# Layer 2's second attention as one program with masked maxima on VectorE, and a new order of products in layer 3

## What was changed

Layer 2's first norm, the root-mean-square norm, the parts, the attention, the projection and the sum become one program, `layer2_heads`, by the helpers of layer 3; it runs ahead of the dilated attention. In its maxima the mask is added by VectorE in the reduction itself (`tensor_tensor_reduce`). In `attention`, and so in layer 3 too, the products of r = 0 and r = 1 are planned next to each other, for maxima and for scores, the values of a step are no longer cut in two halves, and the times of values and copies are worked out in `Timetable`.

```diff
     def __init__(self, mode, start, max_fixed, max_column, step_fixed, step_column, loaded, lead=6.0, lag=1):
...
             for use in unit_maxima(mode, s):
-                self.small.append((a, len(self.small), "max", n, use))
-                a += max_fixed + max_column * sum(x[4] for x in use)
+                length = max_fixed + max_column * sum(x[4] for x in use)
+                self.small.append((a - 0.9 * length * use[0][0], len(self.small), "max", n, use))
+                a += length
...
+        for g, (when, n, k, _, length) in enumerate(self.steps):
+            due = when + length + 0.3 + 4 * lag * self.beat
+            if g + lag < total:
+                due = min(due, self.steps[g + lag][0] + 0.575 * self.steps[g + lag][4])
+            if g:
+                due = max(due, self.values[-1] + 0.01)
+            if k == 0 and n:
+                self.copy.append(self.values[-1] + 0.6)
+                due = max(due, self.copy[-1] + 0.6)
+            self.values.append(due)
...
# attention, maxima on VectorE
+                if masked_maxima and mask is not None:
+                    for col, (_, _, _, _, nk, mask, part) in zip((0, 2 * P), use):
...
+                        ins = ve.tensor_tensor_reduce(masked_out[i % 2][:, 0:nk], bank[:, col:col + nk], kit.mask_row[:, 4 * P - nk:4 * P] if mode == "causal" else
+                                                      kit.mask_qk[:, mask[0]:mask[0] + nk], 1.0, -3.0e38, ALU.add, ALU.max,
+                                                      mpart[n % 2][:, c + col // (2 * P), part:part + 1])
...
# attention, steps on TensorE
-            for i, (p, r) in enumerate(SLOT_HEADS if hw == 1 else [(p, r) for p in range(2) for r in range(2)]):
-                yield when + beat * (i if hw == 1 else 2 * p)
...
-                if hw == 1 and g >= 1 and not alone and i in (1, 2):
-                    yield when + beat * (i + 0.45)
-                    values(g - 1, i - 1)
...
+            for i, r in enumerate((1, 0) if hw == 1 else (0, 1)):
+                if hw == 1:
+                    if e + i >= nst:
+                        pe.wait_ge(probs_ready, e + i - nst + 1)
+                    bank = st[(e + i) % nst][:, c0:c0 + w]
...
+                yield i
...
+        todo = [(when + length * (0.5 * p), 0, g, p) for g, (when, _, _, _, length) in enumerate(times.steps) for p in range(2)]
+        todo += [(when, 1, g, 0) for g, when in enumerate(times.values)]
...
+            for i in scores(g, p, e):
+                if i == 0:
+                    yield when + 0.025 * times.steps[g][4]
...
+def layer2_heads(nc, kit, a, m):
...
+        xn, xr = norm(nc, ctx, lanes, "n2", kit, m.x, m.xn, bank[0:5], 0, scratch, again=(m.g, gain, gain_in, True))
+        q_stored, q_done = parts(nc, ctx, lanes, "f2q", m.g, xr, wq, qkv_in, None, P, PARTS_Q, kit.q2_dram, bank[0:2], 32, False, rope_q, first=xr(3))
+        k_stored, k_done = parts(nc, ctx, lanes, "f2k", m.g, xr, wk, qkv_in, None, 32, PARTS_K, kit.k4_dram, bank[2:4], 33, True, rope_k, first=xr(3))
+        v_ready = token_values(nc, lanes, "f2v", m.g, xr, wv, qkv_in, None, 4, v9, bank[4:6], 34, first=xr(3))
+        times = Timetable("causal", 54, 0.07, 1 / 960, 0.3, 1.7 / SL, 3.0, 7.0)
...
+        heads_ready = attention(nc, ctx, lanes, "f2a", "causal", E8 ** -0.5, kit.q2_dram, kit.k4_dram, parts_stored, True, v9, v_ready, out_tok, kit,
+                                times, bank[0:3], bank[3], bank[4:8], scratch, first=(q_done, k_done, v_ready(1)), masked_maxima=True)
...
+                    ve.tensor_tensor(m.g[:, part], ps[:, :], m.xn[:, part], ALU.add).then_inc(taken, 1)
...
+        heads_out(nc, ctx, lanes, "f2p", kit, out_tok, heads_ready, wo, wo_in, bank[0:2], when, added, first=heads_ready(3))
...
 def layer2_ffn(nc, kit, a, m):
-    layer_norm(nc, "f2n1", kit, m.xn, m.g, a["f2_g1"], rms=True)
...
-        joint(nc, inputs)
-        attend(nc, "f2a", "causal", E8 ** -0.5, kit.q_dram, kit.k4_dram, v_all, 1, out_all, kit)
-        normalise(nc, "f2d", kit, out_all)
-        alone(nc, project, "f2p", [([(g, g) for g in range(4)], 0, None, P, m.g, False)], [heads_of(out_all, g) for g in range(4)],
-                a["f2_wo"], a["c_zero_col"])
-    add_to(nc, "f2x", m.g, m.xn, m.g)
```

More of the change, by code:

```diff
@@ L1525, in __init__ @@
             for k, step in enumerate(unit_steps(mode, s)):
[L1526 to L1531, removed]
+                length = step_fixed + step_column * step[2]
+                self.steps.append((b, n, k, step, length))
+                b += length
+            unit_end.append(b)
+        self.values, self.copy = [], []
+        total = len(self.steps)
+        for g, (when, n, k, _, length) in enumerate(self.steps):
[8 more added lines that the diff above has]
+            self.values.append(due)
+        self.copy.append(self.values[-1] + 0.6)
         for n in range(len(UNITS)):
@@ L1535, in __init__ @@
         self.small.sort(key=lambda x: x[:2])
-        self.end = self.unit_end[-1] + 5.0
+        self.end = self.copy[-1] + 4.5
 def attention(nc, ctx, lanes, tag, mode, scale, q_dram, k_dram, stored, shared_keys, v9, v_ready, out_tok, kit, times,
-              st, ps_o, ps_s, scratch, extra=0.0, first=()):
+              st, ps_o, ps_s, scratch, extra=0.0, first=(), masked_maxima=False):
     hw = 4 if mode == "window" else 2 if len(st[0].shape) == 3 else 1
-    nst, ns = len(st), len(ps_s)
+    nst, ns, ring = len(st), len(ps_s), times.lag + 1
     blocks = GH // hw
@@ L1553, in attention @@
     kst = [sb(f"kst{i}", [P, heads, N], BF16) for i in range(SLOTS)]
-    prob = [scratch[i][:, 0:4 * width].rearrange("p (r h n) -> p r h n", r=2, h=2) for i in range(2)]
+    prob = [scratch[i][:, 0:4 * width].rearrange("p (r h n) -> p r h n", r=2, h=2) for i in range(times.lag + 1)]
     mpart = [sb(f"mpart{i}", [P, 16, 2]) for i in range(2)]
@@ L1559, in attention @@
     rec = [sb(f"rec{i}", [P, 4, GH]) for i in range(2)]
+    masked_out = [sb(f"masked_out{i}", [P, SL]) for i in range(2)] if masked_maxima else None
     ones_set, staged = [sem(f"ones_set{i}") for i in range(SLOTS)], [sem(f"staged{i}") for i in range(SLOTS)]
@@ L1566, in attention @@
     first_step, past_step = {}, {}
-    for g, (_, n, _, _) in enumerate(times.steps):
+    for g, (_, n, _, _, _) in enumerate(times.steps):
         first_step.setdefault(n, g)
@@ L1620, in products @@
                                kst[u % SLOTS][half, 0 if shared_keys else p, k0:k0 + nk],
-                               start=True, stop=mask is None, skip_group_check=True)
+                               start=True, stop=not mask_too, skip_group_check=True)
                 if mask_too:
@@ L1655, in _ @@
                     pe.wait_ge(staged[u % SLOTS], 64 * (u // SLOTS + 1))
-                masked = use[0][5] is not None
+                masked = use[0][5] is not None and not masked_maxima
                 then = times.small[i + 1] if i + 1 < len(times.small) else None
@@ L1715, in _, with values @@
         total = len(times.steps)
-        def values(g, half=None):
-            _, n, k, (kt, off, w, mask) = times.steps[g]
+        def values(g):
+            _, n, k, (kt, off, w, mask), _ = times.steps[g]
             u, s = UNITS[n]
@@ L1721, in values @@
             c0 = 0 if mode == "window" else off
[L1722 to L1728, removed]
+            if k == 0:
+                if n:
+                    pe.wait_ge(o_copied, n)
+                pe.wait_ge(*v_ready(b))
+            pe.wait_ge(probs_ready, (g + 1) * blocks)
             for r in range(2):
@@ L1733, in values @@
                     at = ((b * 8 + kt) * kh_all + head) * 9
[L1734 to L1739, removed]
+                    mm = pe.matmul(ps_o[32 * j:32 * j + 32, off:off + w], v9[:, at:at + 32], prob[g % ring][:, r, p, c0:c0 + w],
+                                   start=k == 0, stop=g + 1 == past_step[n], skip_group_check=True)
@@ L1740, in _, with scores @@
+            mm.then_inc(probs_used, 1)
+        def scores(g, p, e):
+            _, n, k, (kt, off, w, mask), _ = times.steps[g]
             u, s = UNITS[n]
             c0 = 0 if mode == "window" else off
[L1742 to L1749, removed]
@@ L1750, in _ @@
-            for i, (p, r) in enumerate(SLOT_HEADS if hw == 1 else [(p, r) for p in range(2) for r in range(2)]):
-                yield when + beat * (i if hw == 1 else 2 * p)
-                if hw == 1 or (r == 0 and (hw == 2 or p == 0)):
-                    if e >= nst:
+            banks = []
+            for i, r in enumerate((1, 0) if hw == 1 else (0, 1)):
[3 more added lines that the diff above has]
+                    bank = st[(e + i) % nst][:, c0:c0 + w]
+                else:
+                    if i == 0 and e >= nst and (hw == 2 or p == 0):
@@ L1754, in _ @@
                         pe.wait_ge(probs_ready, e - nst + 1)
-                if hw == 1:
-                    bank = st[e % nst][:, c0:c0 + w]
-                else:
```

(74 more changed lines are left out.)

58 lines of the change are left out of this document (42 added, 16 removed).

## The computation

```python
# layer 2, feed-forward part: 2 sequences of 1024 tokens as the kernel runs it, 16 heads of 8, 4 key heads
x = x + _attention(_rmsnorm(x, g1), wq, wk, wv, wo)
x = x + _moe(_rmsnorm(x, g2), gate, w1, w2, w3)
# _attention, inside:
q = q * cos + _rotate_half(q) * sin
k = k * cos + _rotate_half(k) * sin
scores = jnp.einsum('bhqd,bhkd->bhqk', q, k) / jnp.sqrt(jnp.float32(HEAD_DIM))
causal = jnp.tril(jnp.ones((S, S), dtype=bool))
scores = jnp.where(causal, scores, -jnp.inf)
attn = jax.nn.softmax(scores, axis=-1)
out = jnp.einsum('bhqk,bhkd->bhqd', attn, v)
return out.transpose(0, 2, 1, 3).reshape(B, S, D) @ wo
# layer 3: the same without mask and rotation, 16 key heads, out @ Wu.T + bu
```

## Where the time went without the edit

| stretch | us from the start of the span | length |
|---|---|---|
| layer 2's first norm | 1729.8 to 1750.2 | 20 |
| dilated attention (unchanged) | 1755 to 1990 | 235 |
| second attention: norm, parts, loads | 1990 to 2073 | 83 |
| second attention: `attend` | 2073 to 2500 | 427 |
| second attention: division, projection, sum | 2500 to 2546 | 46 |
| layer 2's experts (unchanged) | 2546 to 2743 | 197 |
| layer 3: opening, to its first maxima | 2743 to 2803 | 60 |
| layer 3: steps | 2841 to 3291 | 450 |
| the whole span (the execution took 3310.18) | 0 to 3308.4 | 3308.4 |

### One profiled run, no edit

The page is one execution under the profiler, slowest core; times in us unless marked ns, Lnnn a source line. Parts: engine busy times, 40 slices in busy tenths (PEclk is TensorE's granted clock), DMA queues, the critical chain, the costliest instruction groups (busy, mean ns, idle before and its releaser), DMA issues. The chain is left out here.

```text
span 3308.4 us, 47208 instructions
## 1 busy us (share of the span) xinstructions
PE 2658.8 (80%) x17562; PEld 1329.6 (40%) x17562; DVE 1772.4 (54%) x2901; ACT 1099.3 (33%) x1684; POOL 575.9 (17%) x447
## 2 busy tenths in 40 slices
PE   5599858888994888788445775799997794999998
PEld 3244434433443777777332222232234342233332
DVE  4333345533443777777315764664453355788783
ACT  2022220123331323333233101243342122577776
POOL 0400024100000343434320660200000000111111
PEclk8577779988996989989776886696688796799999
DMA  2412200002102000000120001200000104122210
GB/s 71 99 34 48 49 8 1 4 20 73 50 30 64 2 2 2 3 2 2 64 64 15 0 0 57 40 17 17 9 16 12 61 20 134 41 59 49 59 39 26
DMA packets 60204, 112.82 MB, mean 34 GB/s; under 512 B 14286, under 2 KB 28523, under 8 KB 55787
## 3 DMA queue, kind: packets, MB, share of 16 engines
q1 hardware_dynamic: 57236, 100.62, 11.9%
q0 software_dynamic: 2144, 6.94, 0.6%
q10 hardware_dynamic: 608, 2.18, 0.2%
HBM read 79.42 MB, written 22.00 MB: 31 GB/s over the span
## 5 line engine op out<-in xcount | busy, mean ns | idle before, releaser
L1701 DVE TENSOR_REDUCE l3a_mpart<-l_bank 128x1 f32<-128x512 f32 x512 | 339.5, 688 | 100.0 <-PE l_bank L1619 97.5
L1818 ACT ACTIVATE l_scratch<-l_bank 128x512 f32<-128x512 f32 x512 | 292.7, 599 | 129.3 <-PE l_bank L1762 129.3
L1290 DVE TENSOR_REDUCE f2a_mpart<-f2a_s 128x1 f32<-128x512 f32 (+3 forms) x432 | 225.7, 555 | 182.2 <-PE f2a_s L1182 115.9
L1279 ACT ACTIVATE f2a_prob<-f2a_st 128x1024 f32<-128x1024 f32 (+1 forms) x192 | 150.2, 809 | 211.4 <-PE f2a_st L1236 140.9
L1619 PE MATMUL l_bank<-l3a_kst,l3a_qst 48*128 48x512 bf16 x512 | 184.4, 406 | 28.1 <-DMA l3a_kst<-k_parts 24.9
L783 DVE TENSOR_TENSOR f_hidden<-f_hidden,f_gate 128x512 f32<-128x512 f32 x176 | 121.8, 692 | 145.5 <-ACT f_hidden L760 143.9
L744 PE MATMUL f_pso<-f_hidden,f_w 128*128 128x512 f32 x352 | 179.2, 594 | 3.3 <-DVE f_hidden L783 3.3
L1762 PE MATMUL l_bank<-l3a_qst,l3a_kst 50*128 50x512 bf16 x512 | 178.2, 388 | 1.4 <-ACT l_scratch L1818 1.0
L1179 PE MATMUL f2a_s<-f2a_kst,f2a_qst 48*128 48x512 bf16 (+3 forms) x432 | 159.7, 408 | 23.3 <-DMA f2a_val<-f_v 23.3
L1734 PE MATMUL l_bank<-l_scratch,l_v 128*32 128x256 f32 x2040 | 164.2, 394 | 0.7 <-ACT l_scratch L1818 0.7
L2303 POOL TENSOR_TENSOR mixer_out<-mixer_out,f_gate 128x512 f32<-128x512 f32 x64 | 81.1, 1267 | 442.6 <-ACT mixer_out L2293 442.6
(11 more groups left out here) (552 smaller groups left out, 5255.0 us busy)
## 6 DMA issues: line engine op xcount, KB each, us to landing
f_gate<-gate_rows SPq DMA_DIRECT2D x64, 256.0 KB, 3.7
f_gate<-gate_rows SPq DMA_DIRECT2D x12, 1024.0 KB, 7.2
l0a_val<-l_v SPq DMA_DIRECT2D x12, 512.0 KB, 7.6
l0a_qst<-q_parts SPq DMA_DIRECT2D x12, 384.0 KB, 5.2
l0a_kst<-k_parts SPq DMA_DIRECT2D x12, 384.0 KB, 7.0
f2a_qst<-q_parts SPq DMA_DIRECT2D x12, 384.0 KB, 4.6
f_w<-in_f_w_dram SPq DMA_DIRECT2D x16, 256.0 KB, 2.8
q_parts<-l0q_part SPq DMA_DIRECT2D x6, 512.0 KB, 3.4
```

Source lines behind the costliest of these rows:

```text
L1279: ac.activation(prob[k % 2][:, blk * hw:(blk + 1) * hw, c0:c0 + w], ps_st[e % 2][:, :, c0:c0 + w], ACT.Exp, scale=scale).then_inc(probs_re ...
L1290: return ve.tensor_reduce(mpart[:, i, part:part + 1], ps_s[bank][:, 0:nk], AX.X, ALU.max)
L1701: ins = ve.tensor_reduce(mpart[n % 2][:, c, part:part + 1], bank[:, 0:nk], AX.X, ALU.max)
L1818: ac.activation(prob[g % 2][:, SLOT_HEADS[i][1], SLOT_HEADS[i][0], c0:c0 + w], st[e % nst][:, c0:c0 + w], ACT.Exp, scale=scale).then_inc(p ...
```

## Measured

Faster: a run takes 3.8% less time than it did.

The changed kernel takes 3155.93 us (median of 4 runs, 3151.74 to 3166.64); the kernel before took 3310.78 us in the 4 runs that go with them (3269.76 to 3329.18). The ratio is 0.9619, with a 95% interval of 0.9544 to 0.9695. The gain of 155 us is a little over half of the 271 us that were forecast.

The account below looks back on a forecast made before the run. VectorE was to bound layer 2's attention and waits for two score banks layer 3's steps. From 3326 us, 225 us in layer 2 and 45 us in layer 3 came off: about 3055 us, between 2985 and 3130.

Parts of the forecast that it names:

- 225 us saved in layer 2's second attention: Layer 2's first norm and expert attention as one program: 360 us against some 585 us.
- TensorE was the bound before, and its work fell: Layer 2's 427 us attention: TensorE busy 396 us at clock 0.75; masks leave it, two heads' products run at once.
- VectorE should become the bound: Layer 2's attention: with masks off TensorE, head products paired and token transposes overlapped, VectorE sets the time, 255 us.
- 255 us from the first to the last maximum: Layer 2's attention: 226 us for 384 reductions, plus some 30 us for turning columns, dividing and gaps.
- VectorE's whole term: Layer 2's maxima on VectorE: reductions at 226 us plus turning, dividing and gaps, 255 us together.
- Turning, dividing and the rest: VectorE in layer 2's attention: turning columns, dividing and gaps, about 2 us for each of 16 units, some 30 us.
- the strongest way to fail: Half clock and doubled masked reductions in layer 2, bank stalls in layer 3: near 3330 us; within 2% 0.03, slower 0.01.
- 30 us behind the last maximum: End of layer 2's attention program: the last unit's steps and the projection, about 30 us.
- The opening, forecast at 75 us: Layer 2's program before its maxima: both norms, parts and loads, about 75 us.
- a step of 3.15 us in layer 3, 45 us saved: Layer 3's 128 steps: adjacent pairs and values in one go cut each from 3.5 to about 3.15 us.

## Afterwards

### Why the prediction was right about the direction and wrong about the size

The forecast was 3055 us with a range of 2985 to 3130, from 225 us saved in layer 2's second attention and 45 us in layer 3. Measured were 3155.93 us, a ratio of 0.9619 (0.9544 to 0.9695). The profiled execution shows 168 us saved in layer 2, nothing in layer 3, and 12 us lost in unchanged code ahead of both.

**The main cause of the gain** is layer 2's second attention, which went from 582.8 us, first norm included, to 414.4 us. Of these 168 us, 115 fell in the stretch from the first to the last maximum: TensorE's busy time times its granted clock, its work in us at full clock, went from 294 to 217 us there, at nearly the same clock (0.75 and 0.78). The other 54 us fell in what lies around it, the norms, loads and projection, which took 171 us as separate programs and 117 us in the new one.

A part of the work simply went away: 432 reductions before are nine groups of 48, since the old loop found the maxima of its first group once more at its end and did not use them, and the new program makes eight groups, 384. By the rows of the kernel before, a ninth of the 159.0 and 73.7 us of products and masks is 26 us of TensorE's busy time, or an estimated 19 us of work.

No single ingredient carries the rest. With the new program kept, but its masks back on TensorE and its two array halves planned apart, that part took 502.5 us and its stretch of maxima 374 us: about 80 us of the gain come with the one program, its planned streams and its banks, and about 88 us with the two ingredients together. Each of these two alone is enough, as masks back on TensorE alone gave 292 us in the stretch of maxima, and halves apart alone 296 us, beside 297 us. With both undone and one bank less each for scores and for maxima, that part took 583.7 us in its profile and the kernel 0.9976 of the time before (0.994 to 1.0012). How much the joining is worth without the spare banks is not told apart further: this last run has fewer score banks than the kernel before had.

**Right: TensorE was the bound before, and its work fell.** The masks were a smaller part of it than the forecast's words suggest: put back on TensorE, they brought its work from 217 to 241 us, 24 of the 77 us that it had lost; the ninth group is an estimated 19 of them.

**Wrong: "VectorE should become the bound", with 255 us from the first to the last maximum.** The stretch took 297 us, with VectorE busy for 207 us and TensorE for 278 us, at a mean granted clock of 0.78. One reduction was priced well, as the masked one costs what a plain one does (681 and 685 ns at 512 columns), but VectorE's whole term was 48 us too high. The forecast took the new program's 384 reductions to cover the columns of the 432 before; they cover fewer, as the ninth, unused group is gone, and took 197 us in place of 226. Turning, dividing and the rest added some 10 us of work in place of 30. What was left out was a sum for TensorE at the clock that it is granted. Its 217 us of work are more than VectorE's 207 even at full clock, and at 0.78 they are 278 us. The profile before showed 0.75 in this very stage; the forecast quoted it for the kernel before and set no time for TensorE in the new one. It did name a half clock through this attention as the strongest way to fail, together with a masked reduction of twice the price and stalls on two banks in layer 3: the first came for some 130 of the 297 us, the second not at all, and the stalls came too.

Two runs show that the amount of work alone does not decide here. With a part of TensorE's work taken away (products of probabilities and values over half of the columns), the stretch grew from 297 to 312 us, as the clock fell to 0.54. With VectorE's reductions over half of their columns it fell to 269 us, while TensorE's work stayed at 217 us, as the clock rose to 0.87. Some 11 to 14 us of the miss went away when the exponentials were halved, which frees the score banks sooner.

**Wrong, and smaller: 30 us behind the last maximum.** The last unit's steps and the projection took 45 us. The opening, forecast at 75 us, took 73.

The Trainium skill ("TensorE: Matmul & The Clock Gate", section "What's actually happening") says that TensorE's clock gate is set by how busy the array has been, and that activity releases the throttle. By that rule a stage that keeps TensorE busy should run at full clock. Layer 3 agrees with it, at 0.99 with TensorE busy 97%. Layer 2's stretch does not: with the value products cut to half of their columns TensorE was busy 97% of 312 us at a clock of 0.54. The measurement decides: busy time as the profile counts it does not tell the clock here.

**Wrong: a step of 3.15 us in layer 3, 45 us saved.** The mechanism that was forecast is there: half-array products next to each other, and the values in one go, bring a step without waits for banks from 3.38 to 3.13 us, and with the halves planned apart in the new order a unit takes 30.7 us in place of 28.1. But layer 3 has only two score banks. With both score products of a pair sent at once, TensorE comes to the second bank before ScalarE has read it, and waits in its queue, with all that stands behind. This happens in every second step (3.55 us), because every second step an expert's activation of 0.68 us stands between the exponentials on ScalarE. TensorE's waits for these banks, as its weight loads show them, went from about 9 us before to 58 us. With that activation cut to 32 columns most units took 26.9 us in place of 28.1, and with half exponentials 26.6 us; with a third score bank, taken from the maxima, 26.9 us, and layer 3 got 17 us shorter. The forecast named these waits, and put the average step at 3.15 us all the same; it measured 28.1 / 8 = 3.51 us. Even without the waits a unit would not reach 8 x 3.15 = 25.2 us: the two steps at the border of units take 3.97 and 3.72 us, because TensorE turns columns and outputs there, a term which the sum lacked. With the old order put back in layer 3 alone, layer 3 took 563.0 us, against 564.9 us in the new one.

The Trainium skill ("TensorEngine Tiling (Array Packing)", section "Key Properties") says that a change of tiling mode drains TensorE. The trace is in line with it, at a small price: a half-array product is followed by another after 0.23 us, and by the values, which use the whole height of the array, after 0.30 us.

**Nobody's step: +12 us ahead of layer 2.** The code there is the same; its longest part, layer 1's fast weights, took 509 us at a clock of 0.87 in the profile after and 491 us at 0.91 in that before. Such differences are of the size of the smaller effects here: layer 2's program, the same code, took 414.4 us in one profile and 429.1 us in another. Over ten profiled executions this part ahead ended between 1700 and 1742 us. What makes it vary was not tried.

What stays open is why the granted clock falls. All runs together say only that it fell with masks on TensorE and halves apart (0.64), further with fewer banks (0.55), fell with shorter values (0.54), and rose with masks on TensorE alone (0.85) and with shorter work on VectorE (0.87), each beside 0.78 in the kernel after and each in one profile.

### What to carry to other kernels

Before calling another engine the next bound, work out TensorE's remaining time at the clock that the stage was granted, not at full clock; and allow for less work on TensorE to be paid back in clock, as the halved value products were here. When two ingredients of a change look worthless one by one, undo them together before saying so. Products that are sent in pairs need banks to spare: with two banks for scores in layer 3, a longer instruction between the two readings held up everything in TensorE's queue, and a third bank was worth 17 of 565 us.

### What the runs showed of the hardware that was not expected

- Less work on TensorE made a stage slower: values of half the columns lengthened layer 2's stretch of maxima from 297 to 312 us, as the mean granted clock fell from 0.78 to 0.54 with TensorE busy 97%.
- The same work on TensorE, 237 to 241 us at full clock, took 292, 374 or 450 us, at clocks of 0.85, 0.64 and 0.55, in runs that differ only in the planned order of the products and the number of banks.
- Within one stretch the clock goes up and down with the units. Two stretches of 10 us of the kernel after, with TensorE busy more than 92% in both:

```profile
2013.00:2023.00 10.00, 9.25 (x66) 2.37 (x62) 6.39 (x19) 6.47 (x15) 0.00 (x0) 1.00 0.01 2
2033.00:2043.00 10.00, 9.78 (x54) 3.03 (x50) 5.19 (x23) 2.21 (x8) 0.00 (x0) 0.50 0.01 1
```

In the second, ScalarE ran 8 instructions in place of 15, as few steps fall there and mostly maxima.
